# An LSTM-like recurrence on TensorE: output gates in two halves with banks of their own, another order of the matmuls, and one wait moved

**Trace summary.** The page is one execution under the profiler, slowest core; times in us unless marked ns, Lnnn a source line. Parts: engine busy times, 40 slices in busy tenths (PEclk is TensorE's granted clock), DMA queues, the critical chain, the costliest instruction groups (busy, mean ns, idle before and its releaser), DMA issues. The chain is left out here.

```text
span 8660.4 us, 807149 instructions
## 1 busy us (share of the span) xinstructions
PE 7119.6 (82%) x366104; PEld 5809.4 (67%) x366104; DVE 3790.7 (44%) x20691; ACT 3075.5 (36%) x17349; POOL 1450.0 (17%) x1003
## 2 busy tenths in 40 slices
PE   3333329988999999999999999999999997048588
PEld 1000004446888889999999999999999996037466
DVE  3444410014444444444444444444444444769622
ACT  1223311112333334444444444444444442348322
POOL 1666650000466640000000000000000001000100
PEclk7555559999999999999999999999999998579699
DMA  5111137753211110000000000000000001575310
GB/s 219 5 3 5 5 64 272 265 205 142 72 0 0 0 0 0 0 0 0 0 0 0 0 0 0 0 0 0 0 0 0 0 0 57 211 128 161 92 50 21
DMA packets 266369, 428.76 MB, mean 50 GB/s; under 512 B 157208, under 2 KB 217072, under 8 KB 243076
## 3 DMA queue, kind: packets, MB, share of 16 engines
q1 hardware_dynamic: 126372, 304.92, 11.3%
q0 software_dynamic: 126768, 75.13, 6.2%
q10 hardware_dynamic: 13184, 48.21, 1.4%
HBM read 320.58 MB, written 107.57 MB: 49 GB/s over the span
## 5 line engine op out<-in xcount | busy, mean ns | idle before, releaser
L1072 PE MATMUL sc_HI<-sc_H,sc_V 128*32 128x24 f32 x100096 | 1945.8, 190 | 12.9 <-issue 4.6
L1072 PE MATMUL sc_LO<-sc_H,sc_V 128*32 128x24 f32 x100096 | 1946.3, 194 | 9.2 <-DVE sc_H L1037 5.9
L1072 PEld LDWEIGHTS sc_LO<-sc_H,sc_V 128*32 128x32 f32 x100096 | 1532.6, 109 | 456.5 <-DVE sc_H L1037 269.6
L1098 PE MATMUL sc_junk<-sc_warm 128*32 128x128 bf16 x20332 | 1656.5, 220 | 0.0
L1072 PE MATMUL sc_OG<-sc_H,sc_V 128*32 128x24 f32 x100096 | 1578.3, 193 | 8.1 <-issue 3.6
L1072 PEld LDWEIGHTS sc_HI<-sc_H,sc_V 128*32 128x32 f32 x100096 | 1537.9, 110 | 40.2 <-issue 15.2
L999 ACT ACTIVATE sc_AB<-sc_LO 128x2 f32<-128x2 f32 x3128 | 538.2, 172 | 2696.6 <-PE sc_LO L1072 2694.2
L1072 PEld LDWEIGHTS sc_OG<-sc_H,sc_V 128*32 128x32 f32 x100096 | 1301.2, 108 | 16.5 <-issue 15.1
L1031 DVE TENSOR_TENSOR_SCAN sc_C<-sc_AB 128x2 f32<-128x2 f32 x3128 | 505.6, 162 | 1780.1 <-ACT sc_AB L999 1780.1
L1098 PEld LDWEIGHTS sc_junk<-sc_warm 128*32 128x32 bf16 x20332 | 1241.3, 96 | 0.0
L1037 DVE SCALAR_TENSOR_TENSOR sc_H<-sc_O,sc_Tc 128x1 f32<-128x1 f32 x3128 | 497.9, 159 | 702.5 <-ACT sc_Tc L1005 702.5
(11 more groups left out here) (225 smaller groups left out, 9013.8 us busy)
## 6 DMA issues: line engine op xcount, KB each, us to landing
gc_cnt<-s_count SPq DMA_DIRECT2D x100, 1600.0 KB, 6.7
s_count<-n_zeros ACTq DMA_DIRECT2D x25, 1600.0 KB, 37.6
s_countT<-sc_zeros POOLq DMA_DIRECT2D x25, 1600.0 KB
mx_cnt<-s_count SPq DMA_DIRECT2D x25, 1600.0 KB, 6.7
ga_ct<-s_countT SPq DMA_DIRECT2D x125, 320.0 KB, 3.0
ga_wh<-s_wh SPq DMA_DIRECT2D x125, 128.0 KB, 2.8
n_x<-s_x SPq DMA_DIRECT2D x75, 128.0 KB, 2.1
ga_srow<-s_q SPq DMA_DIRECT2D x1, 6400.0 KB, 23.0
```

The source lines that it names most:

```text
L1072: last = nc.tensor.matmul(bank[32 * q:32 * q + 32, b // STEPS, col:col + W], V[:, k, c:c + 32], H[:, (b - 1) % SLOTS, k:k + 1].to_broadcas ...
L1098: nc.tensor.matmul(junk[0:32, 0:FW], warm[:, 0:32], warm[:, 0:FW], start=True, stop=True)
```

**Old kernel.**

| what | value |
|---|---|
| time, median of 3 | 8656.09 us (8654.77 to 8659.44) |
| the profiled execution: time, span | 8662.01 us, 8660.4 us |
| PE, weight loads, VectorE, ScalarE busy in the span | 7119.6, 5809.4, 3790.7, 3075.5 us |
| steps of the recurrence | 3128 |
| first product of h in two steps running (VectorE, L1037) | starts at 5000.00 and 5001.62 us |
| first weight load behind them (bank LO) | starts at 5000.21 and 5001.83 us |
| stretch of 3500 to 5000 us: PE busy, granted TensorE clock | 1500.00 us, 1.00 |
| stretch of 7400 to 8092 us (another part of the model): PE busy, granted clock | 328.22 us, 0.76 |
| idle of weight loads for the low h, stretch of 4000 to 7800 us | 166.9 us, 1004 times |

**Computes.**

```python
xi, xf, xg, xo = x @ U_i + b_i, x @ U_f + b_f, x @ U_c + b_c, x @ U_o + b_o
def step(carry, xs):
    h, c = carry
    i_t = sigmoid(xi_t + h @ V_i); f_t = sigmoid(xf_t + h @ V_f)
    g_t = tanh(xg_t + h @ V_c);    o_t = sigmoid(xo_t + h @ V_o)
    c_new = h * c + i_t * g_t
    h_new = o_t * tanh(c_new)
    return (h_new, c_new), h_new
```

**Change tried.** The output gates get two banks, OA for the low half and OB for the high half, each with its own semaphore, tanh and seed. On TensorE only one gate's half of HI's low-h matmuls (eight of sixteen recorded instructions) goes ahead of the wait for the high half of h; the other half goes behind LO. The output matmuls are ordered OA, then OB. The small matmuls lose their bank, write into an unused part of LO's other side, and are 10 and 0 instead of 11 and 2. On ScalarE the tanh of OA stands ahead of the tanh of the low c and that of OB between the two tanh of c. On VectorE the wait on w_ready moves from ahead of the low scan to right behind the product that it waits for, with an increment of a new semaphore behind it.

```diff
--- before.py
+++ after.py
@@ -965,7 +965,7 @@
 
 
     W, FW = 24, 128
-    FILL = (11, 2)
+    FILL = (10, 0)
     with Phase(nc, "sc") as ph:
         V = ph.sb("V", [P, 2, 768])
         AB, C = ph.sb("AB", [P, 2, 2, 2]), ph.sb("C", [P, 2, 2])
@@ -975,15 +975,15 @@
         ident, made = transposer(nc, ph)
         idxT, cnt, idx, val = ph.sb("idxT", [P, EB], U32), ph.sb("cnt", [P, EB]), ph.sb("idx", [P, EG], U32), ph.sb("val", [P, EG])
         zeros, zero_ready, zeroed = ph.sb("zeros", [P, N]), ph.sem("zero_ready"), ph.sem("zeroed")
-        LO, HI, OG = ph.ps("LO", [P, 2, BANK]), ph.ps("HI", [P, 2, BANK]), ph.ps("OG", [P, 2, BANK])
-        junk = ph.ps("junk", [P, BANK])
+        LO, HI, OA, OB = (ph.ps(k, [P, 2, BANK]) for k in ("LO", "HI", "OA", "OB"))
         V_in, V_ready, cleared, w_ready = (ph.sem(k) for k in ("V_in", "V_ready", "cleared", "w_ready"))
-        lo_ready, hi_ready, o_ready = (ph.sem(k) for k in ("lo_ready", "hi_ready", "o_ready"))
+        lo_ready, hi_ready, oa_ready, ob_ready, passed = (ph.sem(k) for k in ("lo_ready", "hi_ready", "oa_ready", "ob_ready", "passed"))
         iga_ready, igb_ready, ca_ready, cb_ready, ta_ready, tb_ready, ha_ready, hb_ready = (
             ph.sem(k) for k in ("iga_ready", "igb_ready", "ca_ready", "cb_ready", "ta_ready", "tb_ready", "ha_ready", "hb_ready"))
         lists_in, scattered, added, copied = (ph.sem(k) for k in ("lists_in", "scattered", "added", "copied"))
         block = ph.block()
-        banks = ((LO, 0), (HI, 2), (OG, 4))
+        banks = ((LO, 0, 2), (HI, 2, 2), (OA, 4, 1), (OB, 5, 1))
+        spare = BANK // 2
 
         @block.sync
         def _(sp):
@@ -999,10 +999,13 @@
                     nc.scalar.activation(AB[:, 0, :, 0], LO[:, b // STEPS, now], ACT.Tanh).then_inc(iga_ready, 1)
                     act.wait_ge(hi_ready, t)
                     nc.scalar.activation(AB[:, 1, :, 0], HI[:, b // STEPS, now], ACT.Tanh).then_inc(igb_ready, 1)
-                    act.wait_ge(o_ready, t)
-                    nc.scalar.activation(O[:, :], OG[:, b // STEPS, now], ACT.Tanh)
+                    o = b % STEPS * W
+                    act.wait_ge(oa_ready, t)
+                    nc.scalar.activation(O[:, 0:1], OA[:, b // STEPS, o:o + 1], ACT.Tanh)
                     act.wait_ge(ca_ready, t)
                     nc.scalar.activation(Tc[:, 0:1], C[:, 0, 1:2], ACT.Tanh).then_inc(ta_ready, 1)
+                    act.wait_ge(ob_ready, t)
+                    nc.scalar.activation(O[:, 1:2], OB[:, b // STEPS, o:o + 1], ACT.Tanh)
                     act.wait_ge(cb_ready, t)
                     nc.scalar.activation(Tc[:, 1:2], C[:, 1, 1:2], ACT.Tanh).then_inc(tb_ready, 1)
 
@@ -1026,7 +1029,6 @@
             with dve.Fori(0, LOOPS) as i:
                 for b in range(SLOTS):
                     t = i * SLOTS + b + 1
-                    dve.wait_ge(w_ready, t)
                     dve.wait_ge(iga_ready, t)
                     nc.vector.tensor_tensor_scan(C[:, 0, :], AB[:, 0, 0, :], AB[:, 0, 1, :], 1.0, ALU.add, ALU.mult)\
                         .then_inc(ca_ready, 1)
@@ -1041,6 +1043,8 @@
                     dve.wait_ge(hb_ready, t + 1)
 
                     nc.vector.tensor_tensor(AB[:, :, 0, 1], H[:, b, :], C[:, :, 1], ALU.mult).then_inc(w_ready, 1)
+                    dve.wait_ge(w_ready, t + 1)
+                    dve.sem_inc(passed, 1)
                     if b % STEPS == 0:
 
                         nc.vector.tensor_copy(stage[:, 1 - b // STEPS, :, :], preT[:, :, bass.ds(i * SLOTS + b + STEPS, STEPS)])\
@@ -1055,16 +1059,16 @@
 
             def seed(side):
 
-                for bank, j in banks:
+                for bank, j, n in banks:
                     for q in range(4):
-                        nc.tensor.matmul(bank[32 * q:32 * q + 32, side, 0:2 * STEPS * W], ident[:, 32 * q:32 * q + 32],
-                                         stage[:, side, j:j + 2, :].rearrange("p j s -> p (j s)").unsqueeze(2)
-                                         .to_broadcast([P, 2 * STEPS, W]), start=True, stop=False, tile_position=(0, 32 * q),
+                        nc.tensor.matmul(bank[32 * q:32 * q + 32, side, 0:n * STEPS * W], ident[:, 32 * q:32 * q + 32],
+                                         stage[:, side, j:j + n, :].rearrange("p j s -> p (j s)").unsqueeze(2)
+                                         .to_broadcast([P, n * STEPS, W]), start=True, stop=False, tile_position=(0, 32 * q),
                                          skip_group_check=True)
 
-            def add(bank, j, b, k):
-
-                for g in range(2):
+            def add(bank, j, b, k, gates=(0, 1)):
+
+                for g in gates:
                     col = (g * STEPS + b % STEPS) * W
                     gate, half = PLACE[j + g]
                     for q in range(4):
@@ -1075,7 +1079,7 @@
                 return last
 
             for _ in range(20):
-                nc.tensor.matmul(junk[:, :], warm[:, 0:P], warm[:, :], start=True, stop=True)
+                nc.tensor.matmul(LO[:, 1, :], warm[:, 0:P], warm[:, :], start=True, stop=True)
             pe.wait_ge(staged, 1)
             seed(0)
             with pe.Fori(0, LOOPS) as i:
@@ -1083,19 +1087,23 @@
                     t = i * SLOTS + b + 1
                     pe.wait_ge(ha_ready, t)
                     add(LO, 0, b, 0)
-                    add(HI, 2, b, 0)
+                    add(HI, 2, b, 0, (0,))
                     pe.wait_ge(hb_ready, t)
                     add(LO, 0, b, 1).then_inc(lo_ready, 1)
+                    add(HI, 2, b, 0, (1,))
                     add(HI, 2, b, 1).then_inc(hi_ready, 1)
-                    add(OG, 4, b, 0)
-                    add(OG, 4, b, 1).then_inc(o_ready, 1)
+                    add(OA, 4, b, 0, (0,))
+                    add(OA, 4, b, 1, (0,)).then_inc(oa_ready, 1)
+                    add(OB, 5, b, 0, (0,))
+                    add(OB, 5, b, 1, (0,)).then_inc(ob_ready, 1)
                     if b % STEPS == STEPS - 1:
 
                         pe.wait_ge(staged, i * 2 + b // STEPS + 2)
                         seed(1 - b // STEPS)
 
                     for _ in range(FILL[b % STEPS]):
-                        nc.tensor.matmul(junk[0:32, 0:FW], warm[:, 0:32], warm[:, 0:FW], start=True, stop=True)
+                        nc.tensor.matmul(LO[0:32, 1 - b // STEPS, spare:spare + FW], warm[:, 0:32], warm[:, 0:FW], start=True, stop=True,
+                                         skip_group_check=True)
 
         @block.gpsimd
         def _(pool):

```

**Forecast.** The prediction took the recurrence's chain of latencies as the bound: a step falls from 1.62 to about 1.55 us, 3128 times 0.07 is 219 us, giving 8437, taken as 8430 us; between 8320 and 8560 us in 8 of 10 cases.

**Outcome.** The kernel now needs 2.5% less time.

| kernel | median | range | ratio to before, 95% interval |
|---|---|---|---|
| before | 8655.43 us (4 runs) | 8651.32 to 8659.44 | |
| after the change | 8436.62 us (4 runs) | 8434.58 to 8441.47 | 0.9749 (0.9734 to 0.9763) |

The kernel became 219 us faster. The forecast was 8430 us. Whether its reason holds is another matter, and the rest of this text is mostly about that.

What follows compares the result with a forecast made beforehand.

Steps and rivals of the forecast that it cites:

- the earlier start of the high half of h: On TensorE, eight instructions moved from ahead of the wait to behind LO; the high half could start 0.15 us sooner.
- the loop through the high half: High h to TensorE 0.21 us, HI tanh 0.58 + 0.08, scan 0.20, next high h 0.48: 1.55 us after the change.
- The output tanh still holds the low half: On ScalarE, the prediction claimed the output tanh would no longer hold the low half, since OA precedes OB; no size.
- the low loop: Through low h, TensorE, LO tanh and scan: 1.56 us, or 1.48 if the moved wait explains the scans' difference.
- The term of the high loop that was too long: From the high half's scan on VectorE to the next high h, put at 0.48 us.
- The moved wait and the copies on VectorE fit into its idle time: On VectorE, the wait moved behind its product and the copies were claimed to fit into idle time; no size.
- The way to slower: Fewer small matmuls on TensorE let the granted clock fall; half clock for a fifth of steps, about 8750 us; slower 0.08.
- The extra seed: On TensorE, one seed more in two steps replaces two dropped small matmuls; the ten left end before the next low h.

**Why the prediction had the time right and the reason wrong.**

**The main cause.** The measured gain, 8655.43 to 8436.62 us, rests on halving the output gates. With them whole again, and the new order of the high gates' matmuls and the moved wait kept, the kernel took 8659.81 us, 0.9998 of before (0.9989 to 1.0008). With them halved, and the old order and the old wait, it took 8547.74 us, about half of the gain; the order and the wait give the other half, but only beside the halved gates. Before the change the chain that closed a step of the recurrence was: first matmuls with the high half of h, 0.87 us to the tanh of all output gates, 0.07 to the tanh of the low c queued behind it on ScalarE, 0.23 to the product that makes the low half of h, 0.21 to TensorE and 0.24 to the next matmuls with the high half: 1.62 us, the measured step. These are the tanh of the low c and the next weight loads with the high half of h:

```profile
5001.39 0.20 ACT L1005 ACTIVATE sc_Tc<-sc_C 128x1 f32<-128x1 f32 x1
```

```profile
5002.08 0.25 PEld L1072 LDWEIGHTS sc_LO<-sc_H,sc_V 128*32 128x32 f32 x15
```

Halving the gates alone brings the output tanh from 0.87 to 0.73 us behind those first matmuls, so this chain falls to 1.49 us, with its other links as they were. But a second chain was almost as long: 0.42 us to the tanh of the low gates, 0.27 to the scan, 0.20 to the tanh of the low c, 0.23, 0.21 and 0.25, together 1.58 us. The low scan stood 0.24 us ahead of its tanh before the change, and 0.20 us is all it needs, so this chain had only 0.04 us to spare.

**The step that failed** is the one that took the gain from the earlier start of the high half of h and gave the output tanh no term. The prediction said that TensorE could start the high half 0.15 us sooner and took the step of 1.55 us from the loop through the high half. In the kernel before the change that loop takes, by the prediction's own terms (0.21 to TensorE, 0.58 to the tanh of the high gates, 0.20 to the scan, 0.48 to the product), only 1.47 us, and the step took 1.62, so it wasn't what closed the step, and an earlier start in it alone could not shorten the step. That check would have shown the fault ahead of any run. The earlier start alone brings nothing while the output gates are whole, since the eight instructions moved behind the low gates come ahead of the output gates: 0.06 us less at one end and 0.06 more at the other. After the change the loop through the high half is indeed one of two that close the step, with 0.21, 0.64, 0.21 and 0.43 us, together 1.49.

**The output tanh still holds the low half.** The prediction said that it no longer would. After the change the tanh of the low c still stands 0.07 us behind it, and this chain is the other one that closes the step: 0.80 us to the output tanh, 0.07, 0.22, 0.21 and 0.19, together 1.49.

**The order and the wait shorten the second chain, and only that.** Each takes 0.07 us from its 1.58. With the old order of the high gates' matmuls put back the kernel took 8473.45 us, with the old place of the wait 8429.56 us, and the ordinary step was 1.51 us in both. With both in their new place the second chain would be 1.44 us, and the step stays at the 1.49 us of the two others. The prediction said that if the moved wait was the 0.08 us between the two scans, the low loop would lose it. It was: the scan came 0.20 us behind its tanh instead of 0.27. The Trainium skill, page "Perfetto Trace Analysis", section "Identifying Dependency Chains", says that an instruction that waits on several engines may get extra wait instructions ahead of it; the 0.07 us of a scan with two waits agrees with that.

**The term of the high loop that was too long.** From the high scan to the high product the prediction took 0.48 us; after the change it is 0.43, as the 0.48 held the queue behind the output tanh. The other terms came out: 0.21 to TensorE (0.21), 0.66 to the high tanh (0.64), 0.20 to the scan (0.21). An undisturbed step is 1.49 us, not 1.55.

**"The moved wait and the copies on VectorE fit into its idle time" missed.** They do in three steps of four. In the first step of each round, behind VectorE's turn of the loop, the scan comes 0.38 us behind its tanh instead of 0.21, and the step takes 1.61 us. In the kernel with the wait at its old place that scan is 0.27 us behind its tanh, as every low scan there is: the moved wait holds back the copy of h, from 0.13 to 0.40 us behind the start of the product h*c, and with it the turn. This is what the moved wait costs, and why it brings nothing beside the new order. With two rounds in each turn on VectorE the scan is 0.20 us behind its tanh where a round ends without a turn. In the last step of a round, TensorE's turn adds another 0.08 us: behind a seed, its loads come 0.30 us behind the product of h with a turn and 0.21 without. Four steps take 6.15 us instead of 4 x 1.49 = 5.96.

**That the total came out is luck.** The forecast was 0.07 us less for each of 3128 steps. Measured are 1.623 - 1.538 = 0.085 us in the undisturbed stretch, and 1.835 - 1.824 = 0.01 us for the some 560 steps during which GpSimd issues indirect DMAs: 0.085 x 2568 + 0.01 x 560 = 224 us, against the 219 us measured. (The slower steps of that stretch are also why the 3128 steps took 5202 us before the change and not the 5067 of the prediction.) The high loop was put 0.06 us too long, the turns of the loop, which add 0.05 us to the mean step, were left out, and so was the stretch in which hardly anything is gained; the three cancel.

**The way to slower didn't come.** With 10 and 0 small matmuls the granted clock stayed at 1.00 in the stretch of 3500 to 5000 us, with TensorE busy 1490.61 of 1500 us. The extra seed just fits where no turn follows: its loads end 0.01 us ahead of the next low-h loads. Where the turn follows, it is the seed and the turn together that make these loads 0.08 us late.

**What was not told apart.** The halving is banks, seeds, semaphores and tanh of their own for each half; which of these is needed wasn't tried. The small matmuls were 10 and 0 in every kernel but the one before, so what they are worth beside the halved gates isn't shown.

**What to carry to other kernels.**

In a recurrence, add up each candidate loop and compare the sum with the measured step, and take for each link the least that it needs and not the gap that the trace shows there. By the gaps shown, the chain through the low scan also sums to 1.62 us before the change, but 0.24 us of it was a hand-over that needs 0.20. A loop whose needs fall short of the step has slack, and it is the next limit once the longest is cut. A wait that the profile names ends at an operation that may itself have stood in its engine's queue; a start a constant 0.07 us behind the operation ahead of it on the same engine was the sign here, against 0.08 to 0.16 where something else came last. Parts that shorten the same second-longest chain give nothing before the longest is cut, and nothing more once that chain is no longer among the longest, so undo them one at a time and together.

**What the runs showed of the hardware.**

**A loop of TensorE can be too long for its instructions to stay.** With four steps in a turn, TensorE had no instruction traffic to speak of (18 packets in the whole run); with eight steps in a turn on TensorE, VectorE and ScalarE there were nine packets of 16.4 KB in each turn, TensorE's loads stood still for their own instructions, and the kernel went from 8436.62 to 15720.79 us, 2.07 us for a packet. With eight steps in a turn on VectorE alone there were 18 packets, as before. The Trainium skill, page "Runtime: NRT & Kernel Launch", section "Instruction fetch mechanics", gives TensorE 128 KiB for instructions, refilled in blocks of 16 KiB: nine blocks a turn are 144 KiB, more than that, so the traces agree. It also says that crossing a block costs little as the fetch is mostly hidden; here it was not, at 2.07 us for a block.

**The turn of a loop isn't free and isn't constant.** On VectorE the first scan behind a turn started 0.41 us behind the start of the last copy ahead of it with four steps in a turn, and 0.49 us with eight; without a turn it started 0.24 us behind that copy, held by nothing but its tanh. Measured behind its tanh, the scan was late by 0.17 us (0.38 against 0.21) and by 0.26 us (0.46 against 0.20).

**While GpSimd issues indirect DMAs, TensorE's stream of loads stops for a moment.** In the kernel after the change the loads go on behind such stops of 0.17 to 0.19 us at 2504.14, 2506.01 and 2507.86 us, each some 0.63 us behind the start of an indirect DMA (2503.51, 2505.38 and 2507.23 us). The first of them:

```profile
2504.14 0.20 PEld L1076 LDWEIGHTS sc_OA<-sc_H,sc_V 128*32 128x32 f32 x8 [0.19 <-issue]
```

```profile
2503.51 1.56 POOL L1128 DMA_INDIRECT s_countT<-sc_val,sc_idx  x1 [0.30 <-issue]
```

The indirect DMAs start 1.85 to 1.87 us apart, and a step takes about as long in both kernels (1.835 and 1.824 us), as if it fell into their pace. What the two share, and why a shorter step doesn't slip ahead, was not tried and stays open.
